# A state-space layer on one core: the first three chunks in other PSUM banks and another order, tap products shared by two engines

## The chip, the cores and the metric

The kernel runs on one core of a Trainium2 chip. The metric is device time in microseconds, the median of several executions. Lower is better. The engines are named as the profile names them: PE is TensorE, DVE is VectorE, ACT is ScalarE, POOL is GpSimd, SP is SyncE, which here only issues DMAs.

## What is computed

The cut reference, with B=4, S=1024, d_model=512, d_inner=1024, d_state=16:

```python
xr, gate = jnp.split(x @ W_in.T, 2, axis=-1)
xr = xr + t_emb[:, None, :]
xc = silu(causal_depthwise_conv(xr, W_conv, taps=4) + b_conv)
xn = (xc - mean) / sqrt(var + 1e-5) * ln_g + ln_b
Bm, Cm, dt = jnp.split(xn @ W_xproj.T, 3, axis=-1)
dt = jnp.tanh(dt @ W_dt.T + b_dt) * 0.01
Ad = 1.0 + dt * (-jnp.tanh(A_log));  Bd = Bm * minimum(norm(xn), 1.0)
h  = clip(h * Ad[:, :, None] + Bd[:, :, None] * xn_t[:, None, :], -10, 10)   # 1024 steps, in order
y  = einsum('bd,bdh->bh', C_t, h) + D * xn
out = x + y * silu(gate) @ W_out.T
```

## The kernel before

The 1024 time steps are cut into 32 chunks of T = 32. A chunk has 128 tokens (4 batches by 32 steps). The state of a step lies in one tile of 128x512: DVE makes each step with two instructions, `w` (decay times old state plus the new input, out of a PSUM bank `xb`) and `g` (the clip). PE fills `xb` by pairs of steps (`bring_pair`), and between those it does all matrix products: the input product of a later chunk, the gate product, transposes, the contraction with C, the output product. Each engine has its own list, written by hand: `one(k, ...)` is called for k = -3 to 32, and semaphores join the lists. Three steps ahead of the scan, a chunk is prepared. I call k the place in the loop, and c the chunk that is worked on; they are not the same:

- input product and tap products of chunk c at place c - 3. `in_quad` multiplies 128 channels; four of them are a quad and fill one bank of 512 columns; a chunk has two quads. An f32 matmul leaves two records in the trace, so a quad is 32 records. A tap product is one quarter of a bank (one slice of 128 channels) times one of the four convolution weights, written to SBUF (`taps`); a quad needs 16.
- conv and silu of c: additions over `taps` (quad 0 on POOL into `cv`, quad 1 on DVE into `w`), then the silu on ACT into `xc`.
- transposes of `xc` to tokens (`to_tokens`), statistics (`raw_stats`), layer norm (`normed`, `affine`), splitting into three bf16 parts (`high`, `remainder`, `middle`, `low`) and `u`: at place c - 2. SP copies the parts to `xs` (16 DMAs) and u to `uw` (16 DMAs).
- transposes back for D times xn (`to_channels`, `times_d`) and the gate product of c (two quads, silu on ACT): at place c - 1.

Places -3, -2 and -1 have no scan beside them. There PE, ACT and DVE have orders of their own: `chunk_zero`, `chunk_one`, `chunk_two`, and the first part of DVE's `one`. The scan starts with place 0. In the start the weights are also made: DVE scales the projection by ln_g and ln_b, PE sums them over the channels (`weight_sums`), and every later layer norm needs the sums.

All eight PSUM banks have names: `xb` 0 to 3, `y_ps`, `a_bank`, `b_bank`, `o_ps`. `a_bank` and `b_bank` serve many jobs in turn; `job_a` and `job_b` give each its number, and PE waits for the reader of the job before. In the start the tap products are read from: chunk 0, `b_bank` (ACT) and `y_ps` (ACT); chunk 1, `xb[0]` (ACT) and `xb[1]` (DVE); chunk 2, `b_bank` (ACT) and `y_ps` (DVE).

## Time and profile before

| | us |
|---|---|
| median of 3 runs | 1486.13 (1485.02 to 1486.96) |
| the profiled execution, its own time | 1482.81 |
| its span in the trace | 1481.0 |
| first scan step begins | 84.68 |

The profiled execution is shorter than the median of the runs by 3.3 us. Times in the rows below count from the start of its span. A row of a timeline merges instructions of one line that follow each other: its duration is that of all of them, and what stands in brackets is the idle time of the engine before the first, with what ended it.

### The profile page before, as it was taken

What the parts mean: (1) busy time and instruction counts of PE and PEld (TensorE: products, weight loads), DVE (VectorE), ACT (ScalarE), POOL (GpSimd) and SP (SyncE); (2) the same over time, 40 slices, a digit from 0 to 9 for tenths busy, and PEclk for the clock granted to TensorE, in tenths of its full rate; (3) what the DMA queues carried; (4) which work ended last, traced back from release to release, by engine and by line L of the source; (5) the groups of instructions that cost most, each with busy time, mean ns of one, the idle gap of its engine ahead of it and who ended that gap; (6) DMA issues with size and microseconds to landing.
All of it is one profiled execution on the core that took longest, in us unless ns stands there. A gap on an engine that the chain in (4) does not pass through costs nothing.

```text
span 1481.0 us, 30340 instructions
## 1 busy us (share of the span) xinstructions
PE 1406.7 (95%) x9696; PEld 859.2 (58%) x9696; DVE 1342.2 (91%) x2508; ACT 967.2 (65%) x2439; POOL 998.9 (67%) x955
## 2 busy tenths in 40 slices
PE   6589999999999999999999999999999999998884
PEld 6565656556566556656655566665556666554331
DVE  5699999999999999999999999999999999999993
ACT  5776676776667677666767766677776667775100
POOL 2246777777777877777787777777777777775212
PEclk8899999999999999999999999999999999999986
DMA  6333222333332233333323333332333332223300
GB/s 209 66 61 65 58 64 63 75 71 69 80 68 64 62 72 75 67 79 70 65 63 68 80 64 77 73 65 62 65 77 72 72 77 65 62 56 73 71 18 21
DMA packets 155783, 103.08 MB, mean 70 GB/s; under 512 B 74736, under 2 KB 142576, under 8 KB 155520
## 3 DMA queue, kind: packets, MB, share of 16 engines
q1 hardware_dynamic: 155648, 101.34, 31.7%
q8 instruction: 77, 1.26, 0.4%
q14 instruction: 58, 0.48, 0.1%
HBM read 23.71 MB, written 8.39 MB: 22 GB/s over the span
## 4 chain that ended last, share of the span: by engine, by line
PE 85%; DVE 10%; ACT 2%; issue 2%; POOL 1%; DMA 0%; POOLq 0%; SPq 0%; DVEq 0%; ACTq 0%
PE b_bank L444 23%; PE y_ps L480 15%; PE o_ps L503 15%; PE xb L465 12%; PE a_bank L444 8%; DVE w L1167 5%; PE o_ps L517 4%; DVE g L1172 3%; PE o_ps L496 2%; PE a_bank L549 2%; PE b_bank L528 1%; PE a_bank L457 1%; PE a_bank L528 1%; ACT taps L776 1%; PE o_ps L579 0%
## 5 line engine op out<-in xcount | busy, mean ns | idle before, releaser
L1167 DVE SCALAR_TENSOR_TENSOR w<-g,par,xb 128x512 f32<-128x512 f32 x1024 | 765.3, 747 | 55.5 <-PE xb L465 15.9
L1172 DVE TENSOR_SCALAR g<-w 128x512 f32<-128x512 f32 x1024 | 499.0, 487 | 25.8
L444 PEld LDWEIGHTS b_bank<-x_t,w_in_s 128*128 128x128 f32 x2944 | 348.9, 191 | 88.1 <-issue 85.7
L444 PE MATMUL b_bank<-x_t,w_in_s 128*128 128x128 f32 x2944 | 385.9, 281 | 1.7 <-ACT taps L776 0.9
L776 ACT ACTIVATE taps<-b_bank,vec_s 128x128 f32<-128x128 f32 x960 | 254.9, 418 | 59.5 <-PE b_bank L444 59.4
L480 PE MATMUL y_ps<-g,cw 128*32 128x512 f32 x2048 | 276.3, 612 | 4.1 <-DVE g L1172 3.9
L503 PE MATMUL o_ps<-w_out_s,yg 128*128 128x512 f32 x512 | 273.6, 629 | 3.4 <-POOL yg L1212 3.4
L465 PE MATMUL xb<-xs,uw 64*128 64x512 bf16 x1024 | 224.8, 436 | 19.0 <-DVE w L1167 18.8
L465 PEld LDWEIGHTS xb<-xs,uw 64*128 64x128 bf16 x1024 | 73.2, 140 | 177.8 <-issue 80.7
L1203 POOL TENSOR_TENSOR y_sum<-y_sum,d_xn 128x512 f32<-128x512 f32 x64 | 94.5, 1477 | 114.9 <-DVE w L1167 90.9
L444 PEld LDWEIGHTS a_bank<-x_t,w_in_s 128*128 128x128 f32 x1024 | 126.4, 195 | 53.0 <-issue 50.3
L444 PE MATMUL a_bank<-x_t,w_in_s 128*128 128x128 f32 x1024 | 138.8, 285 | 4.1 <-ACT d_xn L796 4.1
L503 PEld LDWEIGHTS o_ps<-w_out_s,yg 128*128 128x128 f32 x512 | 81.5, 193 | 92.0 <-issue 87.1
L248 POOL TENSOR_TENSOR cv<-taps 128x512 f32<-128x512 f32 x61 | 74.6, 1223 | 76.7 <-ACT taps L776 55.4
L297 POOL TENSOR_TENSOR x_tok<-x_tok,g_row 128x342 f32<-128x342 f32 (+1 forms) x90 | 96.2, 1068 | 42.4 <-DVE w L1167 34.0
L1212 POOL TENSOR_TENSOR yg<-y_sum,gate 128x512 f32<-128x512 f32 x64 | 89.8, 1402 | 41.2 <-DVE w L1167 31.2
L769 ACT ACTIVATE xc<-cv 128x512 f32<-128x512 f32 x61 | 68.8, 1128 | 62.0 <-POOLq L278 61.7
L301 POOL TENSOR_TENSOR x_tok<-x_tok,b_row 128x342 f32<-128x342 f32 (+1 forms) x90 | 101.2, 1125 | 11.0 <-DVE w L1167 6.3
L318 POOL TENSOR_TENSOR parts<-rem,parts 128x342 bf16<-128x342 f32 (+1 forms) x90 | 89.3, 992 | 22.6 <-DVE w L1167 13.3
L258 POOL TENSOR_TENSOR cv<-cv,taps 128x512 f32<-128x512 f32 x61 | 81.5, 1336 | 33.6 <-DVE w L1167 29.2
L309 POOL TENSOR_TENSOR rem<-x_tok,parts 128x342 f32<-128x342 f32 (+1 forms) x90 | 94.0, 1044 | 10.4 <-DVE w L1167 8.1
L266 POOL TENSOR_TENSOR cv<-cv,taps 128x256 f32<-128x256 f32 (+1 forms) x90 | 86.3, 959 | 20.9 <-DVE w L1167 12.2
(114 smaller groups left out, 1542.8 us busy)
## 6 DMA issues: line engine op xcount, KB each, us to landing
xs<-parts SPq DMA_DIRECT2D x512, 128.0 KB
x_in<-x_d SPq DMA_DIRECT2D x32, 256.0 KB
uw<-u_turned SPq DMA_DIRECT2D x512, 4.0 KB
x_res<-x_d SPq DMA_DIRECT2D x32, 256.0 KB
out_d<-o_sb SPq DMA_DIRECT2D x32, 256.0 KB
w_in_s<-w_in_d SPq DMA_DIRECT2D x4, 512.0 KB, 7.0
w_in_s<-w_in_d SPq DMA_DIRECT2D x1, 2048.0 KB, 16.7
w_out_s<-w_out_d SPq DMA_DIRECT2D x1, 2048.0 KB, 21.2
```

Of the source, the lines that this page charges most:

```text
L297: eng.tensor_tensor(row[:, cols], row[:, cols], g_flat[:, cols], ALU.mult).then_inc(ln_step, 1)
L301: eng.tensor_tensor(row[:, cols], row[:, cols], b_flat[:, cols], ALU.add).then_inc(x_ready, 1)
L309: eng.tensor_tensor(rem_row[:, third[i]], x_row[kp][:, third[i]], part_row[:, 0, third[i]], ALU.subtract).then_inc(rem_ready, 1)
L444: mm = pe.matmul(bank[:, TOK * s:TOK * s + TOK], w_in_s[:, c, col0 + chan(jh):col0 + chan(jh) + P], src[:, c, :], start=(c == 0), stop=(c ...
L465: mm = pe.matmul(xb[(2 * p + r) % XB][:, :], uw[kp][64 * r:64 * r + 64, :, p], xs[kp][64 * r:64 * r + 64, p, :], start=True, stop=True)
L480: mm = pe.matmul(y_ps[32 * c:32 * c + 32, :], cw[grp][:, 32 * s:32 * s + 32], g[:, t % RING, :], start=(r == 0), stop=(r == 3), tile_posit ...
L503: mm = pe.matmul(o_ps[:, :], yg[:, B * jh:B * jh + B, :], w_out_s[:, jh, :], start=(jh == 0), stop=(jh == NT - 1))
L776: last = act.activation(taps[quad][:, d, tap, :, HIST:HIST + T], bank[:, TOK * d:TOK * d + TOK].rearrange("p (b t) -> p b t", b=B), ACT.Co ...
L1167: dve.scalar_tensor_tensor(out=w[:, :], in0=g[:, (t - 1) % RING, :], scalar=par[kp][:, 0, t:t + 1], in1=xb[t % XB][:, :], op0=ALU.mult, op ...
L1172: dve.tensor_scalar(g[:, t % RING, :], w[:, :], LIM, -LIM, ALU.min, ALU.max).then_inc(clipped, 1)
L1203: pool.tensor_tensor(y_sum[:, :, :], y_sum[:, :, :], d_xn[kp][:, :, :].rearrange("p a (b t) -> p (a b) t", t=T)[:, :, sl], ALU.add).then_i ...
L1212: pool.tensor_tensor(yg[:, :, sl], y_sum[:, :, :], gate[kp][:, :, :].rearrange("p a (b t) -> p (a b) t", t=T)[:, :, sl], ALU.mult).then_in ...
```

## The change

The first three places get one list per engine (`start_up`). What it does:

- *Banks.* Chunk 0's quads go half to `b_bank` and half to `xb[0]`, and half to `y_ps` and half to `xb[1]`; chunk 1's to `xb[2]`, and to `xb[3]` and `xb[0]`; chunk 2's to `y_ps` and `xb[1]`. The gate product of chunk 0 goes to `xb[2]` and `xb[3]`, not to `a_bank` and `b_bank`.
- *Tap products.* ACT and DVE share three of the six quads, two slices each: both quads of chunk 0 and quad 1 of chunk 1. Quad 0 of chunk 1 and quad 1 of chunk 2 are DVE's, quad 0 of chunk 2 is ACT's. ACT has 40 and DVE 56, before 64 and 32.
- *Weights.* DVE scales them with six two-input multiplications (`weights`) instead of 32 one-input ones.
- *Order.* Input products, the gate product (`first_gate`) and x's third transpose stand earlier; the conv of chunk 2 stands ahead of the normalization of place -1 and writes quad 1 to `y_row`; the scan's first step waits for four silus and not for six. The DMAs of SP keep their order.

The diff, cut to its core:

```diff
-            if has(c, 3, NCH):
-                eng.wait_ge(silu_done, c * 2 + quad)
-            elif has(c, 1, 2):
-                eng.wait_ge(silu_done, c * 2)
+                eng.wait_ge(early_free[quad], 2 * c + 2)
+                if quad == 0 and c > 0:
+                    eng.wait_ge(silu_done, c * 2 - 1)
+                if quad == 1 and c == 1:
+                    eng.wait_ge(silu_done, 2)
             tp, step = taps[quad], conv_step[quad]
             rows = total[:, :].rearrange("p (a b t) -> p a b t", a=4, b=B)
...
                 if not (at(k, 0) and p < 2):
                     pe.wait_ge(x_used, k * T + (2 * p - 2))
+                elif p == 1:
...
+            def early_in(c, quad, banks):
+
+                for s in range(4):
+                    bank, jh = banks[s // 2], 4 * quad + s
+                    for i in range(KC):
+                        mm = pe.matmul(bank[:, TOK * s:TOK * s + TOK], w_in_s[:, i, chan(jh):chan(jh) + P], x_t[c][:, i, :],
+                                       start=(i == 0), stop=(i == KC - 1))
+                    if s % 2:
+                        mm.then_inc(early_full[quad], 1)
+
+            def start_up():
 
                 x_transpose(-3)
                 channel_rows()
                 pe.wait_ge(xt_ready, 1)
                 pe.wait_ge(first_loaded, FIRST * DMA)
-                project_in(b_bank, b_full, x_t[0], 0)
+                pe.wait_ge(rows_ready, 1)
+                early_in(0, 0, (b_bank, xb[0]))
...
-                project_in(y_ps, early_full[1], x_t[0], 1)
+                pe.wait_ge(rows_ready, 4)
+                early_in(0, 1, (y_ps, xb[1]))
                 x_transpose(-2)
                 weight_sums()
-
-            def chunk_one():
-
+                pe.wait_ge(xt_ready, 2)
+                early_in(1, 0, (xb[2], xb[2]))
+                pe.wait_ge(early_free[0], 2)
                 to_tokens(-2, 0)
                 to_tokens(-2, 1)
                 raw_stats(-2)
-                pe.wait_ge(xt_ready, 2)
-                pe.wait_ge(rows_ready, 4)
-                project_in(xb[0], early_full[0], x_t[1], 0)
-                project_in(xb[1], early_full[1], x_t[1], 1)
+                x_transpose(-1)
+                early_in(1, 1, (xb[3], xb[0]))
+                pe.wait_ge(xt_ready, 3)
+                pe.wait_ge(early_free[1], 2)
+                early_in(2, 0, (y_ps, y_ps))
+                early_in(2, 1, (xb[1], xb[1]))
+                turn_u(-2)
                 select(-1, 0)
+                pe.wait_ge(late_loaded, LATE * DMA)
+                pe.wait_ge(early_free[0], 4)
+                for s in range(4):
+                    in_quad(xb[2], first_full, x_t[0], 0, DI, s)
+                pe.wait_ge(early_free[1], 4)
+                for s in range(4):
+                    in_quad(xb[3], first_full, x_t[0], 1, DI, s)
                 to_tokens(-1, 0)
                 to_tokens(-1, 1)
                 raw_stats(-1)
...
+                pe.wait_ge(early_free[1], 6)
...
-                open_b(-1, B_GATE1)
-                for s in range(4):
-                    in_quad(b_bank, b_full, x_t[0], 1, DI, s)
                 turn_u(-1)
+                pe.wait_ge(early_free[0], 6)
...
+            def weights():
...
+                for which, dst in ((0, w_all), (1, w_shift)):
+                    scale = vec_s[:, :, V_G + which:V_G + which + 1]
+                    dve.tensor_tensor(dst[:, :, 0:NS], w_proj[:, :, 0:NS, 0], scale.to_broadcast([P, NT, NS]), ALU.mult)
+                    for kind in range(2):
+                        last = dve.tensor_tensor(dst[:, :, NS + 32 * kind:NS + 32 * kind + 32], w_proj[:, :, :, 1 + kind],
+                                                 scale.to_broadcast([P, NT, 32]), ALU.mult)
+                    last.then_inc(w_ready, 1)
...
+            def start_up():
+
+                early_taps(0, 0, xb[0], 2)
+                weights()
+                early_taps(0, 1, xb[1], 2)
+                dve.wait_ge(bias_ready, 1)
+                conv(dve, w, 0, 1)
+                dve.wait_ge(w_rows_full, 1)
+                dve.tensor_copy(w_rows[:, :, :].rearrange("p a b -> p (a b)"), o_ps[:, 0:2 * KIND]).then_inc(w_rows_ready, 1)
+                early_taps(1, 0, xb[2], 0)
+                dve.wait_ge(w_rows_ready, 1)
+                normalize(-2, 0)
+                early_taps(1, 1, xb[0], 2)
+                lows(-2, 0)
+                conv(dve, w, 1, 1)
+                early_taps(2, 1, xb[1], 0)
+                conv(dve, y_row, 2, 1)
+                normalize(-1, 1)
+                lows(-1, 1)
...
-                dve.wait_ge(silu_done, 6)
+                dve.wait_ge(silu_done, 4)
```

PE's rows before, from the weight sums to the input products of chunk 1 (L579 is the weight sums, L528 the transposes to tokens of place -2, L517 the statistics, L444 an input product):

```order
L579 MATMUL o_ps<-w_all,ones_w 128x80 x8
L579 MATMUL o_ps<-d_xn,ones_w 128x80 x8
L528 MATMUL b_bank<-ident_s,xc 128x128 x4
L528 MATMUL a_bank<-ident_s,xc 128x128 x4
L517 MATMUL o_ps<-w_all,xc 128x81 x8
L444 MATMUL xb<-x_t,w_in_s 128x128 x32
```
and now (L577 the weight sums, L587 an input product, L526 the transposes, L515 the statistics, L453 x's third transpose):

```order
L577 MATMUL o_ps<-w_all,ones_w 128x80 x8
L577 MATMUL o_ps<-d_xn,ones_w 128x80 x8
L587 MATMUL xb<-x_t,w_in_s 128x128 x16
L526 MATMUL b_bank<-ident_s,xc 128x128 x4
L526 MATMUL a_bank<-ident_s,xc 128x128 x4
L515 MATMUL o_ps<-w_all,xc 128x81 x8
L453 MATMUL a_bank<-ident_s,x_in 128x128 x4
L587 MATMUL xb<-x_t,w_in_s 128x128 x16
```
The input product of chunk 1's quad 0 (x16) has moved ahead of the transposes of place -2.

PE's rows before, up to the second pair of scan rows (L444 is an input product into `b_bank` and `y_ps`, then the gate product into `a_bank` and `b_bank`, L549 the transposes back, L465 a pair):

```order
L444 MATMUL b_bank<-x_t,w_in_s 128x128 x16
L549 MATMUL a_bank<-order_s,x_tok 128x128 x4
L444 MATMUL y_ps<-x_t,w_in_s 128x128 x16
L549 MATMUL a_bank<-order_s,x_tok 128x128 x4
L444 MATMUL a_bank<-x_t,w_in_s 128x128 x16
L465 MATMUL xb<-xs,uw 128x512 x2
L444 MATMUL b_bank<-x_t,w_in_s 128x128 x16
L556 MATMUL a_bank<-ident_b,u_parts 128x128
L465 MATMUL xb<-xs,uw 128x512 x2
```
and now (L587 the last input products, L440 the gate product, L526 and L515 tokens and statistics of place -1, L547 the transposes back, L463 a pair):

```order
L587 MATMUL y_ps<-x_t,w_in_s 128x128 x16
L587 MATMUL xb<-x_t,w_in_s 128x128 x16
L554 MATMUL a_bank<-ident_b,u_parts 128x128
L537 MATMUL a_bank<-order_s,bcd 32x32 x8
L440 MATMUL xb<-x_t,w_in_s 128x128 x32
L526 MATMUL b_bank<-ident_s,xc 128x128 x4
L526 MATMUL a_bank<-ident_s,xc 128x128 x4
L515 MATMUL o_ps<-w_all,xc 128x81 x8
L547 MATMUL a_bank<-order_s,x_tok 128x128 x8
L463 MATMUL xb<-xs,uw 128x512 x2
L554 MATMUL a_bank<-ident_b,u_parts 128x128
L463 MATMUL xb<-xs,uw 128x512 x2
```
The input products of chunk 2 have moved up to those of chunk 1, and the gate product (now x32) from both sides of the first pair to a place ahead of the transposes of place -1.

DVE's rows before, from the tap products of place -2 to the start of the normalization of place -1 (L340 is low, L248 to L276 a conv, L1054 the start of the normalization):

```order
L1094 TENSOR_SCALAR taps<-xb,vec_s 128x4x32 x16
L340 TENSOR_TENSOR parts<-rem,parts 128x512 x2
L248 TENSOR_TENSOR w<-taps 128x512
L258 TENSOR_TENSOR w<-w,taps 128x512
L266 TENSOR_TENSOR w<-w,taps 128x512
L229 COPY taps<-taps 128x64x3
L276 TENSOR_TENSOR w<-w,conv_bias 128x512
L1054 SCALAR_TENSOR_TENSOR bcd_part<-w_rows,raw 128x80
```
and now (L336 low, L244 to L272 a conv, L1083 tap products):

```order
L336 TENSOR_TENSOR parts<-rem,parts 128x512 x2
L244 TENSOR_TENSOR w<-taps 128x512
L254 TENSOR_TENSOR w<-w,taps 128x512
L262 TENSOR_TENSOR w<-w,taps 128x512
L226 COPY taps<-taps 128x64x3
L272 TENSOR_TENSOR w<-w,conv_bias 128x512
L1083 TENSOR_SCALAR taps<-xb,vec_s 128x4x32 x16
L244 TENSOR_TENSOR y_row<-taps 128x512
L254 TENSOR_TENSOR y_row<-y_row,taps 128x512
L262 TENSOR_TENSOR y_row<-y_row,taps 128x512
L226 COPY taps<-taps 128x64x3
L272 TENSOR_TENSOR y_row<-y_row,conv_bias 128x512
```
Sixteen tap products and the conv of chunk 2 have moved ahead of the normalization of place -1, out of its middle.

## Rows read from the trace of the kernel before

**Rows 1.** The page: busy time by engine, and the chain that ended last.

```profile
PE 1406.7 (95%) x9696; PEld 859.2 (58%) x9696; DVE 1342.2 (91%) x2508; ACT 967.2 (65%) x2439; POOL 998.9 (67%) x955
...
PE 85%; DVE 10%; ACT 2%; issue 2%; POOL 1%; DMA 0%; POOLq 0%; SPq 0%; DVEq 0%; ACTq 0%
```

**Rows 2.** TensorE's timeline: start, duration (us), engine, line, tiles, count, idle before.

```profile
26.40 3.70 PE L579 MATMUL o_ps<-w_all,ones_w 128*128 128x80 f32 x16 [5.48 <-DVE d_xn L1126]
...
33.31 1.06 PE L528 MATMUL b_bank<-ident_s,xc 128*128 128x128 f32 x4
...
34.82 1.91 PE L517 MATMUL o_ps<-w_all,xc 128*128 128x81 f32 x16
...
58.62 1.08 PE L528 MATMUL b_bank<-ident_s,xc 128*128 128x128 f32 x4 [6.82 <-ACT xc L769]
...
77.81 5.99 PE L444 MATMUL a_bank<-x_t,w_in_s 128*128 128x128 f32 x32 [1.73 <-ACT d_xn L796]
...
84.10 3.84 PE L444 MATMUL b_bank<-x_t,w_in_s 128*128 128x128 f32 x32
```

**Rows 3.** Windows of TensorE: length, busy, granted clock, DMA share, GB/s.

```profile
23.00:25.00 2.00, 0.00 (x0) 0.84 1.01 428
...
31.00:33.00 2.00, 2.00 (x11) 0.50 0.10 38
```

**Rows 4.** VectorE's timeline of the start, columns as in rows 2.

```profile
16.83 0.51 DVE L1120 COPY gate<-o_ps 128x256 f32<-128x256 f32 x1 [4.21 <-PE o_ps L593]
...
19.39 1.16 DVE L1126 TENSOR_SCALAR w_all<-gate,vec_s 128x64 f32<-128x64 f32 x1
...
37.11 0.30 DVE L1054 SCALAR_TENSOR_TENSOR bcd_part<-w_rows,raw 128x80 f32<-128x80 f32 x1 [3.23 <-ACT raw L831]
...
45.93 4.22 DVE L1094 TENSOR_SCALAR taps<-xb,vec_s 128x128 f32<-128x128 f32 x16
50.07 1.28 DVE L340 TENSOR_TENSOR parts<-rem,parts 128x512 bf16<-128x512 f32 x2
...
76.34 0.80 DVE L248 TENSOR_TENSOR w<-taps 128x512 f32<-128x512 f32 x1
77.17 1.56 DVE L258 TENSOR_TENSOR w<-w,taps 128x512 f32<-128x512 f32 x1
...
80.46 0.68 DVE L276 TENSOR_TENSOR w<-w,conv_bias 128x512 f32<-128x512 f32 x1
...
84.68 0.75 DVE L1167 SCALAR_TENSOR_TENSOR w<-g,par,xb 128x512 f32<-128x512 f32 x1 [0.33 <-issue]
...
88.48 0.75 DVE L1167 SCALAR_TENSOR_TENSOR w<-g,par,xb 128x512 f32<-128x512 f32 x1 [1.35 <-PE xb L465]
```

**Rows 5.** GpSimd's timeline of the start, columns as in rows 2.

```profile
19.33 1.16 POOL L248 TENSOR_TENSOR cv<-taps 128x512 f32<-128x512 f32 x1 [14.04 <-ACT taps L776]
...
23.37 1.05 POOL L276 TENSOR_TENSOR cv<-cv,conv_bias 128x512 f32<-128x512 f32 x1
...
49.95 3.05 POOL L258 TENSOR_TENSOR cv<-cv,taps 128x512 f32<-128x512 f32 x1
```

**Rows 6.** ScalarE's timeline of the start, columns as in rows 2.

```profile
44.46 4.23 ACT L776 ACTIVATE taps<-xb,vec_s 128x128 f32<-128x128 f32 x16
...
49.74 1.28 ACT L880 ACT_TABLE_LOAD   x1
...
57.39 1.08 ACT L769 ACTIVATE xc<-w 128x512 f32<-128x512 f32 x1
...
76.54 1.12 ACT L796 ACTIVATE d_xn<-a_bank,vec_s 128x128 f32<-128x128 f32 x4
```

**Rows 7.** SyncE's DMA issues in the timeline, and ident_s's in the DMA view (KB, us to landing).

```profile
42.37 13.16 SPq L368 DMA_DIRECT2D xs<-parts  x16
...
55.58 8.41 SPq L379 DMA_DIRECT2D uw<-u_turned  x10
...
ident_s<-ident_d SPq DMA_DIRECT2D x1, 64.0 KB, 2.8
```

More of the change, by code:

```diff
@@ L785, in taps_of @@
                 act.wait_ge(taps_free[quad], k + 4)
-                tap_products(k, quad, b_bank, b_free)
+                for d in range(4):
+                    for tap in range(TAPS):
+                        last = act.activation(taps[quad][:, d, tap, :, HIST:HIST + T],
+                                              b_bank[:, TOK * d:TOK * d + TOK].rearrange("p (b t) -> p b t", b=B),
+                                              ACT.Copy, scale=vec_s[:, 4 * quad + d, tap:tap + 1])
+                last.then_inc(b_free, 1)
             def times_d(k, np_, h):
@@ L885, in decays, with early_taps, first_gate @@
                 act.sem_inc(a_free, 1)
-            def chunk_zero():
+            def early_taps(c, quad, bank, hi):
+                act.wait_ge(early_full[quad], 2 * c + hi // 2)
+                act.wait_ge(taps_free[quad], c + 1)
+                for d in range(hi):
+                    for tap in range(TAPS):
+                        last = act.activation(taps[quad][:, d, tap, :, HIST:HIST + T],
+                                              bank[:, TOK * d:TOK * d + TOK].rearrange("p (b t) -> p b t", b=B),
+                                              ACT.Copy, scale=vec_s[:, 4 * quad + d, tap:tap + 1])
+                last.then_inc(early_free[quad], hi // 2)
+            def first_gate(quad, bank):
+                act.wait_ge(first_full, quad + 1)
+                act.activation(gate[0][:, 4 * quad:4 * quad + 4, :].rearrange("p a b -> p (a b)"), bank[:, :],
+                               ACT.Silu).then_inc(first_gates, 1)
+            def start_up():
                 x_out(-3, 0)
@@ L952, in one @@
+                times_d(-1, 0, 0)
+                high(-1, 1, 1)
+                x_norm(-1)
+                times_d(-1, 0, 1)
+                middle(-1)
+                silu(2, 0, cv)
+                silu(2, 1, y_row)
+                u_rows(-1, 1)
+            def one(k, kp, k3):
+                if not has(k, 0, NCH):
+                    if at(k, -3):
+                        start_up()
                     return
@@ L1085, in make_u, with early_taps @@
                                       ALU.subtract).then_inc(u_split, 1)
-            def tap_products(k):
-                bank = xb[1] if k == -2 else y_ps
-                dve.wait_ge(early_full[1], k + 4)
-                dve.wait_ge(taps_free[1], k + 4)
-                for d in range(4):
+            def early_taps(c, quad, bank, lo):
+                dve.wait_ge(early_full[quad], 2 * c + 2)
+                dve.wait_ge(taps_free[quad], c + 1)
+                for d in range(lo, 4):
                     for tap in range(TAPS):
-                        last = dve.tensor_scalar(taps[1][:, d, tap, :, HIST:HIST + T],
+                        last = dve.tensor_scalar(taps[quad][:, d, tap, :, HIST:HIST + T],
@@ new lines, in normalize, with lows @@
+            def normalize(k, kp):
+                project(k, kp, 0)
+                for piece in range(3):
+                    variance(k, piece)
+                project(k, kp, 1)
+                affine(dve, k, kp, 0)
+                affine(dve, k, kp, 1)
+                remainder(dve, k, kp, 0)
+                remainder(dve, k, kp, 1)
+                for piece in range(5):
+                    make_u(k, kp, piece)
+            def lows(k, kp):
+                low(dve, k, kp, 0)
+                low(dve, k, kp, 1)
```

194 lines of the change are left out of this document (53 added, 141 removed).

## The prediction

> **What bounds the kernel now.** I read the page first [rows 1]: TensorE is busy for 95% of the span and carries 85% of the chain that ended last, so in the 32 scanned chunks nothing but TensorE's own work counts. The change touches none of that. It touches what comes before the first scan step, so the timeline of TensorE there comes next [rows 2]. The reader is to see the times that cut the start into stages: the weight sums (L579) begin at 26.40 after 5.48 us of idling; the first transposed xc (L528, place -2) begins at 33.31; that of place -1 at 58.62; the gate product (L444) at 77.81. The clock windows [rows 3] say that the granted clock, after TensorE had stopped at 20.9, was 0.84 on average from 23 to 25 us and still 0.50 from 31 to 33, while the weight sums ran: the lower of its two levels, 1.2 GHz in place of 2.4. VectorE's timeline [rows 4] has the end of the start: its first scan step is at 84.68, and the third waits 1.35 us, because 32 records of the gate product (84.10, 3.84 us) stand ahead of the second pair. The timelines of GpSimd [rows 5], ScalarE [rows 6] and the DMA issues of SyncE [rows 7] show what runs beside it. Since TensorE has no slack later, each us by which the scan starts earlier should come off the end.
>
> **The change in four stages.** The sum is made against the profiled execution's own time, 1482.81 us (span 1481.0). The median of the runs is 1486.13, 3.3 us more, and I carry that offset along unchanged.
>
> *Stage A, to the transposes of place -2 (33.31 before).* Thirty-two scalings become six broadcast multiplications. Before, they and the copy ran from 16.83 until TensorE's wait for them ends at 26.40 [rows 2, 4], partly because single ones of 64 elements took 1.16 us instead of about 0.25 while GpSimd's additions ran [rows 4, 5]. Now VectorE first makes 8 tap products, half of the 4.22 us of 16, from 14.8 to 16.9; the copy takes 0.51, so the six begin at 17.4. Six such operations are not in the trace; they hold 1280 elements per partition. The nearest row, an addition of 512 elements in 0.68 (L276), makes 1.7 us of them, so 19.1 undisturbed. The other bound: GpSimd's five conv operations now start when the last tap product ends, at 17.0, and take 5.1 us as before (19.33 to 24.42 [rows 5]); if each multiplication waits for one, the last ends at 22.9. I take 21.5, nearer to the second, since single-source operations were already held up there. TensorE is free at 20.9. The gap falls from 5.48 to 0.6 us, so I expect no fall of the clock, and the 32 records of the weight sums take twice the 1.91 of 16 records at full clock, 3.8 us, not 6.9. Moved ahead of the transposes is the input product of chunk 1 (32 records, 3.84): 21.5 + 3.8 + 3.8 = 29.2. Stage A gives -4.1, with bounds -4.8 (TensorE never waits: 28.5) and -2.8 (30.5).
>
> *Stage B, from there to the transposes of place -1 (25.3 before).* VectorE makes 16 tap products (4.2 us) while TensorE transposes and sums; ScalarE has its first copies and one more 512-element copy of x_t in that time, for which I take 0.7 (bounds 0 and the 1.12 of four 128-element scalings [rows 6]). Before, the norm was ready 11.15 us into the stage (44.46 less 33.31). GpSimd's conv now runs beside VectorE's affine additions, and an addition beside it took 1.56 instead of 0.7 [rows 4]: 0 to 2.6 us over three, I take 1.5. So the norm comes at 13.35. Then ScalarE: before, 16 tap products and two casts took 5.28 (44.46 to 49.74), with 8 it is 3.2; table load 1.28; the decay and u_turned operations about 0.8; 16 tap products of chunk 2, 4.2; table load 1.28; two silus 2.0 (1.08 a piece, overlapping). Together 12.8. The stage ends at 26.1, which is +0.8; VectorE's own list (u, 8 products, two lows, conv, 16 products) ends within half a us of that, so the cover of either is thin. I count +0.7, bounds -0.8 and +1.8. What it buys is that chunk 2's tap products and both gate products (twice 3.84 on TensorE, which has nothing else to do here) are done when it ends.
>
> *Stage C, from there to the first scan step (26.06 before).* Before, it held 16 tap products on each of two engines, then the gate product at 77.81 in 5.99 us at a falling clock, and then the first pair. Now VectorE is the bound: the conv of chunk 2, 4.8 us as before (76.34 to 81.14 [rows 4]) with a bound of 6.4 if all its parts alternate with GpSimd; I take 5.6. It starts 0.2 before the stage. Then the normalization of place -1: in place -2 this took 37.11 to 51.35, 14.24 us, less the 4.22 of tap products and 1.28 of a table load that now passes under the conv: 8.75. Two groups of four d_xn scalings stand in ScalarE's list in front of what VectorE waits for: 2.2. Sum 5.6 + 8.75 + 2.2 - 0.2 = 16.35. Stage C gives -9.7, bounds -10.9 and -8.9.
>
> *Stage D, the first steps.* The wait of 1.35 us at the third step goes. But TensorE has nothing to do for most of stage C, and starts the scan at the lower clock. The price of one such start is in [rows 2]: 32 records took 5.99 at 77.81 and 3.84 at 84.10, so 2.15. Stage D costs +0.8, bounds -0.9 and +2.3. The two silus of chunk 2 now run after the first step instead of before it; step one doesn't need them, the next transposes do, and the pair of step four is queued behind those.
>
> Sum: -4.1 + 0.7 - 9.7 + 0.8 = -12.3. The scan starts at 84.68 - 13.1 = 71.6. From 1482.81 this is 1470.5, and with the 3.3 of the median **1473.8**.
>
> Nothing moves on SyncE's queue, but its work shrinks less than the rest. The second set of parts is ready at 29.2 + 13.35 + 3.2 = 45.8; ten of the sixteen copies of xs follow at 0.82 each (13.16 over 16 [rows 7]), to 54.0, then the 16 of uw in 12.32, to 66.3, and landing, for which I take ident_s's 2.8: 69.1. The first pair needs it at 71. It is hidden by 2 us only.
>
> **A rule weighed.** The row: a scaling of 64 elements took 1.16 beside a GpSimd addition that took 1.16 [rows 4, 5], and an addition with two inputs 1.56. The Trainium skill (SBUF — State Buffer, section "Who interferes with whom") says that an operation of VectorE with two inputs in SBUF contends with a GpSimd operation that reads SBUF, and that the second to issue fully blocks. The rule speaks against the change, which turns one-input scalings into two-input multiplications. By it every one of the six could wait for a whole GpSimd operation; the undisturbed row would give stage A -4.8, the rule -2.8.
>
> **The rivals.**
> 1. *GpSimd holds VectorE each time.* Six multiplications, the affine additions and the last conv each wait for one GpSimd operation: A -2.8, B +1.8, C -8.9, D +0.8, together -9.1, so 1477.0. For it: the 1.56 row. Against: the 4.8 of that same conv, and two lows in 1.28 at 50.07 with GpSimd in an addition. Chance 0.22. It is the time that the skill's rule above would give if it struck everywhere.
> 2. *The clock falls in the short gap.* The weight sums take 6.9 and what follows pays a cold start: 3.1 + 2.15 = +5.3, so 1479.1. For it: once low, the clock was still at 0.50 after five us of these sums [rows 3]. Against: after the stop at 20.9 it had not fallen for good before 23 [rows 3], and the gap is now 0.6. Chance 0.17.
> 3. *The copies of xs and uw are late* by as much again as their slack: 1476 or so. Chance 0.08.
> 4. *The gain is given back in the first chunk:* the transposes queue behind the late silus and the scan loses there what it won. From -12.3 this needs 9 us or more, to 1483 and up. Chance 0.05.
> 5. *Slower.* ScalarE and VectorE now make products of one quad side by side into one tile. If reading two banks at once or writing one tile doubles a product (0.26 to 0.52), VectorE's 56 products, all of them on the bound, cost 14.6 us more: 1488.4. It decides from 0.22 us per product. Against: 16 products on each engine ran side by side from 44.46 and 45.93 in 4.23 and 4.22, though into two tiles. Chance 0.04.
>
> My forecast has 0.44, with its own range 1471 to 1476.5.
>
> **How the numbers follow.** 1473.8 is the likeliest. The range takes in rivals 1 to 3 and the upper bounds of the stages: 1470.5 to 1480. Faster by over 0.2% (3 us, about what a measurement can tell) are the forecast and rivals 1 to 3, 0.91; the fourth is 0.05, the fifth 0.04.
>
> **What would show it.** In the profile after: weight sums start near 21.5 and end by 25.5 at a clock of 1.00; the transposes of the first chunk near 29, of the second near 55; the first scan step near 71.6; the step-three wait gone, the granted clock below 1.00 in the first steps; VectorE without long idle from 29 on; the later chunks as long as before. I would be wrong if one of the first three transposes waits for a bank, if tap products take more than 0.26 us, or if the first pair waits for uw.

## The result and the profile after

The kernel takes **1477.84 us** (median of 5 runs, 1477.54 to 1479.47), before beside it 1486.13 (5 runs, 1485.02 to 1487.13). The ratio is **0.9948, interval 0.9937 to 0.996**: 8.3 us faster. The forecast was 1473.8 with a range of 1470.5 to 1480. Three of its four stages came out within half a us. The first gave a loss in place of a gain, and an offset between the profiled run and the median, which I had carried along, closed by chance: had the offset held, the stages as measured would have given 1480.7, above the range.

The profiled execution took 1477.81 (span 1476.0), 5.0 less than that of before. The page answers to [rows 1]. TensorE's work is the same; 24 tap products have moved from ScalarE to VectorE, 6.8 us less on the one and 4.7 more on the other.

```profile
PE 1404.4 (95%) x9696; PEld 857.8 (58%) x9696; DVE 1346.9 (91%) x2506; ACT 960.4 (65%) x2415; POOL 997.6 (68%) x955
...
PE 86%; DVE 10%; issue 2%; ACT 2%; DMA 0%; POOL 0%; POOLq 0%; SPq 0%; DVEq 0%; ACTq 0%
```

TensorE's timeline after, against [rows 2]: weight sums (L577), the input product moved behind them (L587), the transposes of places -2 and -1 (L526), and the start of the scan.

```profile
8.03 1.12 PE L453 MATMUL a_bank<-ident_s,x_in 128*128 128x128 f32 x4 [8.03 <-DMA vec_s<-vec_d]
...
24.77 2.01 PE L577 MATMUL o_ps<-w_all,ones_w 128*128 128x80 f32 x16 [2.26 <-DVE d_xn L1098]
26.62 3.56 PE L577 MATMUL o_ps<-d_xn,ones_w 128*128 128x80 f32 x16
29.97 5.46 PE L587 MATMUL xb<-x_t,w_in_s 128*128 128x128 f32 x32
35.27 0.60 PE L526 MATMUL b_bank<-ident_s,xc 128*128 128x128 f32 x4
...
61.34 0.63 PE L526 MATMUL b_bank<-ident_s,xc 128*128 128x128 f32 x4 [1.88 <-ACT xc L767]
...
73.65 1.11 PE L547 MATMUL a_bank<-order_s,x_tok 128*128 128x128 f32 x4 [9.07 <-ACT d_xn L789]
74.70 0.65 PE L463 MATMUL xb<-xs,uw 64*128 64x512 bf16 x2
...
80.87 1.08 PE L526 MATMUL b_bank<-ident_s,xc 128*128 128x128 f32 x4 [3.36 <-ACT xc L767]
```

The transposes of place -2 come at 35.27, not at 29.2 as forecast and not even at 33.31 as before. The clock windows (length; busy us of PE, its weight loads, DVE, ACT, POOL; granted clock; DMA share; GB/s) show half of why, as [rows 3] did:

```profile
23.00:25.00 2.00, 0.23 (x2) 0.23 (x3) 2.00 (x4) 1.89 (x3) 1.41 (x2) 1.00 0.91 371
25.00:27.00 2.00, 2.00 (x19) 2.00 (x18) 1.90 (x8) 0.64 (x1) 0.00 (x0) 0.92 0.29 121
27.00:29.00 2.00, 2.00 (x11) 2.00 (x11) 1.93 (x4) 0.00 (x0) 0.00 (x0) 0.50 0.29 120
...
33.00:35.00 2.00, 2.00 (x18) 2.00 (x17) 0.00 (x0) 0.00 (x0) 0.00 (x0) 0.88 0.00 0
```

VectorE and GpSimd show the other half (against [rows 4] and [rows 5]). The six multiplications (19.05 to 24.72) stand beside GpSimd's conv and take 5.67 us; alone they take 2.2 (experiment 2):

```profile
19.05 0.98 DVE L1096 TENSOR_TENSOR w_all<-gate,vec_s 128x128 f32<-128x128 f32 x1
19.95 1.84 DVE L1098 TENSOR_TENSOR w_all<-gate,vec_s 128x256 f32<-128x256 f32 x2
21.71 1.26 DVE L1096 TENSOR_TENSOR d_xn<-gate,vec_s 128x128 f32<-128x128 f32 x1
22.90 1.82 DVE L1098 TENSOR_TENSOR d_xn<-gate,vec_s 128x256 f32<-128x256 f32 x2
...
60.55 1.54 DVE L244 TENSOR_TENSOR y_row<-taps 128x512 f32<-128x512 f32 x1
...
67.27 0.30 DVE L1044 SCALAR_TENSOR_TENSOR bcd_part<-w_rows,raw 128x80 f32<-128x80 f32 x1 [0.16 <-DVE y_row L272]
...
78.19 0.74 DVE L1170 SCALAR_TENSOR_TENSOR w<-g,par,xb 128x512 f32<-128x512 f32 x1
...
83.50 0.75 DVE L1170 SCALAR_TENSOR_TENSOR w<-g,par,xb 128x512 f32<-128x512 f32 x1 [0.38 <-PE xb L463]
86.29 0.27 DVE L1031 TENSOR_SCALAR var<-raw,square 128x1 f32<-128x1 f32 x1 [0.79 <-ACT raw L824]
```

```profile
18.78 1.11 POOL L244 TENSOR_TENSOR cv<-taps 128x512 f32<-128x512 f32 x1 [13.49 <-DVE taps L1083]
19.96 1.51 POOL L254 TENSOR_TENSOR cv<-cv,taps 128x512 f32<-128x512 f32 x1
21.61 1.21 POOL L262 TENSOR_TENSOR cv<-cv,taps 128x512 f32<-128x512 f32 x1
```

The copies of uw, against [rows 7]: 57.38 plus 14.31 is 71.7, and the first pair goes at 74.70, right behind the transposes back and without a wait of its own. They were hidden.

```profile
57.38 14.31 SPq L375 DMA_DIRECT2D uw<-u_turned  x16
```

| stage, us | before | forecast | after |
|---|---|---|---|
| A, to the transposes of place -2 | 33.31 | 29.2 | 35.27 |
| B, to those of place -1 | 25.31 | 26.0 | 26.07 |
| C, to the first scan step | 26.06 | 16.35 | 16.85 |
| first chunk (step 1 to step 1) | 42.3 | 43.1 | 43.3 |

The second chunk takes 43.7 and the later ones 43.0 in both, so what is lost or won by 121.5 us (127.0 before) stays, but for 0.4 us of the 5.4.

The first chunk is 1.0 longer, and not because of its start: in its first 15 us VectorE waits 1.17 us (0.38 and 0.79), before 1.35. The rest is one wait at its 21st step:

```profile
98.02 3.50 PE L440 MATMUL b_bank<-x_t,w_in_s 128*128 128x128 f32 x16 [0.96 <-ACT taps L776]
...
105.58 0.75 DVE L1170 SCALAR_TENSOR_TENSOR w<-g,par,xb 128x512 f32<-128x512 f32 x1 [1.01 <-PE xb L463]
```

```profile
99.00:101.00 2.00, 2.00 (x11) 2.00 (x11) 1.86 (x5) 1.97 (x8) 1.55 (x3) 0.50 0.11 6
```

Sixteen records of an input product took 3.50 us where before took 2.05, because the granted clock had fallen again behind idle times of 0.62 and 0.96 us. Before kept it at 1.00 behind 0.70 and 0.88. Of the fourteen traces of this case only this one and that of experiment 4 lose the clock at this place.

### The profile page after: what moved, and what is told of

Same layout as the page of the kernel before. It is cut to its first block, busy times and chain, and to the rows that moved or that the text cites. A ratio compares the mean times of both kernels' runs of the same rounds, so it can differ in the third digit from the quotient of the medians.

```text
span 1476.0 us, 30315 instructions
## 1 busy us (share of the span) xinstructions
PE 1404.4 (95%) x9696; PEld 857.8 (58%) x9696; DVE 1346.9 (91%) x2506; ACT 960.4 (65%) x2415; POOL 997.6 (68%) x955
## 4 chain that ended last, share of the span: by engine, by line
PE 86%; DVE 10%; issue 2%; ACT 2%; DMA 0%; POOL 0%; POOLq 0%; SPq 0%; DVEq 0%; ACTq 0%
PE b_bank L440 23%; PE y_ps L478 15%; PE o_ps L501 15%; PE xb L463 12%; PE a_bank L440 8%; DVE w L1170 5%; PE o_ps L515 4%; DVE g L1175 3%; PE o_ps L494 2%; PE a_bank L547 2%; PE b_bank L526 1%; PE a_bank L453 1%; PE a_bank L526 1%; ACT taps L776 1%; DVE taps L1083 1%
## 5 line engine op out<-in xcount | busy, mean ns | idle before, releaser
L440 PEld LDWEIGHTS b_bank<-x_t,w_in_s 128*128 128x128 f32 x2848 | 339.3, 192 | 86.9 <-issue 84.5
L440 PE MATMUL b_bank<-x_t,w_in_s 128*128 128x128 f32 x2848 | 376.0, 282 | 1.0 <-ACT taps L776 1.0
L776 ACT ACTIVATE taps<-b_bank,vec_s 128x128 f32<-128x128 f32 x928 | 246.4, 418 | 57.2 <-PE b_bank L440 57.2
L463 PE MATMUL xb<-xs,uw 64*128 64x512 bf16 x1024 | 225.3, 437 | 20.9 <-DVE w L1170 20.8
L463 PEld LDWEIGHTS xb<-xs,uw 64*128 64x128 bf16 x1024 | 73.3, 140 | 180.4 <-issue 79.2
L440 PEld LDWEIGHTS a_bank<-x_t,w_in_s 128*128 128x128 f32 x992 | 120.9, 192 | 50.9 <-issue 48.2
L440 PE MATMUL a_bank<-x_t,w_in_s 128*128 128x128 f32 x992 | 133.1, 282 | 2.4 <-ACT d_xn L789 2.4
L1218 POOL TENSOR_TENSOR yg<-y_sum,gate 128x512 f32<-128x512 f32 x64 | 89.6, 1401 | 41.2 <-DVE w L1170 34.3
L244 POOL TENSOR_TENSOR cv<-taps 128x512 f32<-128x512 f32 x61 | 74.5, 1221 | 56.9 <-DVE taps L1083 28.9
```

Of the source, the lines that this page charges most:

```text
L440: mm = pe.matmul(bank[:, TOK * s:TOK * s + TOK], w_in_s[:, c, col0 + chan(jh):col0 + chan(jh) + P], src[:, c, :], start=(c == 0), stop=(c ...
L463: mm = pe.matmul(xb[(2 * p + r) % XB][:, :], uw[kp][64 * r:64 * r + 64, :, p], xs[kp][64 * r:64 * r + 64, p, :], start=True, stop=True)
L776: last = act.activation(taps[quad][:, d, tap, :, HIST:HIST + T], b_bank[:, TOK * d:TOK * d + TOK].rearrange("p (b t) -> p b t", b=B), ACT. ...
L1218: pool.tensor_tensor(yg[:, :, sl], y_sum[:, :, :], gate[kp][:, :, :].rearrange("p a (b t) -> p (a b) t", t=T)[:, :, sl], ALU.mult).then_in ...
```

## The experiments

All twelve were timed beside runs of before, four or five runs each, eleven for experiments 4 and 5. Intervals of the ratios are about ±0.0014, 2 us either way (±0.001 for those two), so differences between kernels below that are read from the traces, one of each kernel.

**1. The input product ahead of the weight sums** (`e1`), so that TensorE has work while the six multiplications run.

```
-                weight_sums()
                 pe.wait_ge(xt_ready, 2)
                 early_in(1, 0, (xb[2], xb[2]))
+                weight_sums()
```

> The changed kernel with one edit: TensorE's input product of chunk 1 stands ahead of the weight sums instead of behind them. Theory 1 (the gap of 2.3 us ahead of the weight sums let the clock fall, and 64 records behind it took 10.5 us instead of 7.5): the product fills the gap from 23.2 to 26.9, the sums follow from 26.9 to 30.6 at a granted clock of 1.00, the transposes of place -2 begin near 30.8 instead of 35.3, the scan starts near 73.7, the median falls by about 4.5 us to 1473. Theory 2 (the clock does not matter, the six scalings beside GpSimd set the time): the sums can't start before 24.7 and nothing else changes in their place, TensorE does the same work, so the transposes come at most 1 us earlier and the median stays within 1 us of 1477.8.

Measured: 1473.5, ratio 0.9921 (0.9908 to 0.9935). The multiplications still take 5.7 us (18.27 to 23.95), but TensorE's gap is 0.69, the clock stays at 1.00 and the transposes come at 30.37, 4.9 us earlier:

```profile
22.41 3.84 PE L587 MATMUL xb<-x_t,w_in_s 128*128 128x128 f32 x32 [0.69 <-ACT x_t L829]
26.09 1.91 PE L577 MATMUL o_ps<-w_all,ones_w 128*128 128x80 f32 x16
...
30.37 0.63 PE L526 MATMUL b_bank<-ident_s,xc 128*128 128x128 f32 x4 [0.58 <-ACT xc L767]
```

**2. GpSimd's first conv waits for the scalings** (`e2`), the other cause alone.

```
             pool.wait_ge(second_loaded, SECOND * DMA)
+            pool.wait_ge(w_ready, 2)
```

> The changed kernel with one edit: GpSimd's first conv waits until the scaled weights are ready. Theory 1 (the six multiplications took 5.7 us because each waited for a GpSimd operation): they now take about 2 us, end near 21, the weight sums start right behind the transposes of x at 22.5 with no gap, run at full clock, the transposes of place -2 begin near 30 instead of 35.3, and the median falls by about 5 us to 1473. GpSimd's conv ends some 2 to 3 us later, still ahead of the second silu. Theory 2 (the six are slow by themselves, by their broadcast operand or strides): they take 5.7 us again, and the median stays at 1477.8 or rises a little.

Measured: 1472.21, ratio 0.9913 (0.9899 to 0.9926). The same six take 2.2 us alone:

```profile
18.78 0.33 DVE L1096 TENSOR_TENSOR w_all<-gate,vec_s 128x128 f32<-128x128 f32 x1
19.03 0.90 DVE L1098 TENSOR_TENSOR w_all<-gate,vec_s 128x256 f32<-128x256 f32 x2
19.84 0.32 DVE L1096 TENSOR_TENSOR d_xn<-gate,vec_s 128x128 f32<-128x128 f32 x1
20.07 0.92 DVE L1098 TENSOR_TENSOR d_xn<-gate,vec_s 128x256 f32<-128x256 f32 x2
```

The sums follow at 22.07 without a gap, and the transposes come at 29.86.

**3. Both** (`e3`).

> After, with both repairs: GpSimd's first conv waits until the six scalings are done, and the input product of chunk 1 stands ahead of the weight sums. Theory 1 (contention and the clock are two links of one chain, and either repair alone already brings the transposes of place -2 to about 30.1, where they wait for ScalarE's xc): nothing adds up. Scalings 2.2 us, clock 1.00, transposes at 29.9 to 30.4, still waiting for xc, first scan step at 72.5 to 73, median 1471.5 to 1473.5. Rival (the two are separate costs that add): another 2 us or more off, transposes at 28 or earlier, median 1470 or less.

Measured: 1472.91, ratio 0.991 (0.9895 to 0.9926); transposes at 30.04, scan at 73.3. Nothing adds up: contention and clock are links of one chain. Either repair removes the clock's fall. The transposes then wait 0.58 and 0.48 us for ScalarE's xc in experiments 1 and 2, and in experiment 3 TensorE comes to them without idling. The scan starts 0.5 us later than in experiment 2 (72.9 there), but the span is 1473.0 against 1470.0: the first chunk takes 45.3 us against 43.8, and the second 43.7 against 42.7. VectorE's waits in the first 15 us of the scan are:

```profile
78.66 0.75 DVE L1170 SCALAR_TENSOR_TENSOR w<-g,par,xb 128x512 f32<-128x512 f32 x1 [0.39 <-PE xb L463]
...
82.49 0.27 DVE L1031 TENSOR_SCALAR var<-raw,square 128x1 f32<-128x1 f32 x1 [1.84 <-ACT raw L824]
...
83.73 0.75 DVE L1170 SCALAR_TENSOR_TENSOR w<-g,par,xb 128x512 f32<-128x512 f32 x1 [0.51 <-PE xb L463]
...
87.84 0.75 DVE L1170 SCALAR_TENSOR_TENSOR w<-g,par,xb 128x512 f32<-128x512 f32 x1 [1.57 <-PE xb L463]
```

That is 4.3 us of waiting, where experiment 2 has 3.2 and after 1.2. Experiments 2 and 3 both start the scan at clock 0.50; it is back at 1.00 at 84 us in experiment 2 and at 87 in experiment 3.

The second chunk's difference comes from later on. Late in the first chunk TensorE waits 2.36 to 2.41 us for ScalarE's d_xn, in every one of the fourteen traces. In eleven, that of experiment 3 among them, the clock fell behind it; in experiments 2, 6 and 7 it stayed at 1.00, VectorE's waits at steps 29, 31 and 35 are missing, and the second chunk takes 42.7. After first, experiment 2 last:

```profile
110.47 1.16 PE L440 MATMUL a_bank<-x_t,w_in_s 128*128 128x128 f32 x8 [2.41 <-ACT d_xn L789]
...
113.00:115.00 2.00, 2.00 (x10) 1.24 (x7) 1.90 (x4) 1.16 (x2) 0.69 (x1) 0.50 0.00 0
...
106.20 1.16 PE L440 MATMUL a_bank<-x_t,w_in_s 128*128 128x128 f32 x8 [2.40 <-ACT d_xn L789]
...
107.00:109.00 2.00, 2.00 (x17) 0.81 (x16) 1.86 (x5) 1.97 (x3) 0.79 (x1) 1.00 0.00 0
```

Why the same idle time keeps the clock in one trace and loses it in another stays open. It makes a single trace 1 to 2 us longer or shorter, so a difference of that size between two traces is by itself no effect of an edit.

**4. The 32 old scalings in after** (`e4`), and **5. the six new ones in before** (`e5`): the weights' part undone, and done alone.

```
-                for which, dst in ((0, w_all), (1, w_shift)):
-                    scale = vec_s[:, :, V_G + which:V_G + which + 1]
-                    dve.tensor_tensor(dst[:, :, 0:NS], w_proj[:, :, 0:NS, 0], scale.to_broadcast([P, NT, NS]), ALU.mult)
...
+                            for jh in range(NT):
+                                scale = vec_s[:, jh, V_G + which:V_G + which + 1]
+                                dve.tensor_scalar(dst[:, jh, 0:NS], w_proj[:, jh, 0:NS, 0], scale, None, ALU.mult)
```

> The changed kernel with the 32 one-input scalings put back for the six two-input ones. If the six are worth what stage A assumed, the scalings again take about 9 us, the sums start near 28 after a gap of over 5 us, at the lower clock, and the transposes of place -2 begin near 40: the median rises by 4 to 5 us to 1482 or more. If the six gain nothing beside GpSimd (each held for a whole operation), the scalings end near 25 as now and the median stays at 1477.8.

> The kernel before with the six multiplications alone. GpSimd's first conv starts only at 19.3 there, so the six run alone from 17.4 and end near 19.5; the weight sums start at 21 behind x's transposes at full clock and end near 25. The transposes of place -2 then wait for the second silu, near 29.5 to 30.5, instead of 33.3. If nothing else is lost: -3 us. But TensorE idles ahead of those transposes, the clock falls, and transposes and statistics at the lower clock give back 1 to 3. I expect a median of 1483 to 1486. The rival (the six are slow by themselves) has them end at 23 and the median at 1484 to 1486 too, but with the row of the six at over 5 us.

Measured: 1484.45 (0.9985, 0.9976 to 0.9994) for the undoing, 6.6 above after, and 1483.66 (0.9986, 0.9976 to 0.9995) for the six alone in before, 2.6 us below it. In stage A the two agree. With the old scalings in after they run to 26.98, the sums run at the lower clock, and the transposes come at 38.50, 3.2 later. In before the six take 2.2 us, as no conv runs beside them yet, and the transposes come 3.1 us earlier. But there TensorE has nothing to do ahead of the transposes, and works on at the lower clock:

```profile
30.23 1.09 PE L528 MATMUL b_bank<-ident_s,xc 128*128 128x128 f32 x4 [5.36 <-ACT xc L769]
...
31.96 3.54 PE L517 MATMUL o_ps<-w_all,xc 128*128 128x81 f32 x16
...
64.09 6.33 PE L444 MATMUL b_bank<-x_t,w_in_s 128*128 128x128 f32 x32 [0.78 <-ACT x_t L836]
```

These two took 1.91 and 3.81 before. The scan then starts at 85.4, later than the 84.68 of before: what stage A won is given back. In after the moved input product stands in that gap. That it is what makes the short scalings pay is argued from this, as no run moved the product alone. Of the 6.6 us of experiment 4, 3.2 are stage A's; another 2.7 are its first chunk (46.0 us against 43.3), with the clock low until 94.

**6. The conv of chunk 2 behind the first remainder** (`e7`), and **7. GpSimd's conv of chunk 2 behind VectorE's** (`e12`): two ways to part the two convs in stage C.

```
                 remainder(dve, k, kp, 0)
+                if at(k, -1):
+                    conv(dve, y_row, 2, 1)
                 remainder(dve, k, kp, 1)
...
-                conv(dve, y_row, 2, 1)
```

```
                 elif has(k, -3, -1):
+                    if at(k, -1):
+                        pool.wait_ge(conv_done[1], 3)
                     conv(pool, cv, k + 3, 0)
```

> After, with VectorE's conv of chunk 2 moved behind the normalization's affine and first remainder operations of place -1, so that it no longer runs beside GpSimd's conv and fills the 1.44 us for which VectorE waits there. Theory 1 (stage C is bound by VectorE, and 3.4 of the conv's 6.6 us are waiting for GpSimd): the conv takes 3.2 to 3.6 us, first scan step 3 to 4.5 us earlier, at 73.7 to 75.2, unless uw (landed at 71.7) holds the first pair; median 1473.5 to 1475. Rival (the contention only moves: VectorE's first normalization operations now run beside GpSimd and ScalarE's chain bounds the stage): first scan step at 76.5 or later, median 1476.5 or more.

> After, with one wait added: GpSimd starts its conv of chunk 2 only when VectorE has finished its own. VectorE's conv then runs alone, in the time in which it waits for the raw statistics of place -1 anyway. Theory 1 (two engines' additions in SBUF hold each other up, and what VectorE's conv does at 60.5 to 67.1 delays the normalization): VectorE's five operations take 3.2 us in place of 6.6, first scan step 2 to 3.5 us earlier, at 74.7 to 76.2, first chunk 43 to 44, median 1475 to 1476.5. Rival (the waiting only changes place, since GpSimd's conv now runs beside the affine additions, as in the run with the conv moved behind them the gain was 1.2 and not 4): affine additions of 1.0 to 1.5 us and a first scan step at 77 or later, median 1477 or more.

Measured: 1475.27 (0.993, 0.9916 to 0.9943) and 1475.56 (0.9927, 0.9913 to 0.9941). In both each addition of the conv takes 0.69 in place of 1.54, as theory 1 said, but stage C is only 0.9 and 1.6 us shorter (scan at 77.0 in both), as the rivals said. The medians lie below the rivals' times (1476.5 and 1477 or more); by the traces, 1.1 us of that is the second chunk, shorter in these two as told under experiment 3. In the first, VectorE then waits for the raw statistics and later holds up its own remainder:

```profile
64.16 1.11 DVE L1044 SCALAR_TENSOR_TENSOR bcd_part<-w_rows,raw 128x80 f32<-128x80 f32 x1 [3.92 <-ACT raw L824]
...
71.01 0.69 DVE L244 TENSOR_TENSOR y_row<-taps 128x512 f32<-128x512 f32 x1
```

In the second, ScalarE's chain (statistics, table load) binds, and the waiting moves to the short and the affine operations that now run beside GpSimd:

```profile
66.79 1.07 DVE L1051 SCALAR_TENSOR_TENSOR bcd<-bcd_part,rstd,w_rows 128x80 f32<-128x80 f32 x1
...
68.76 1.35 DVE L323 TENSOR_TENSOR x_tok<-x_tok,b_row 128x512 f32<-128x512 f32 x1
```

**8. and 9. Matmuls that nobody reads, in TensorE's idle 9.07 us** (`e6`, `e13`): 48, 8 and 16 of them, then 26, 8, 8 and 8.

```
+            def keep_busy(n):
+                for i in range(n):
+                    pe.matmul(y_ps[:, 0:TOK], w_in_s[:, i % KC, chan(0):chan(0) + P], x_t[0][:, i % KC, :], start=True, stop=True)
...
                 raw_stats(-1)
+                pe.wait_ge(early_free[0], 6)
+                keep_busy(48)
                 to_channels(-1, 0, 0)
+                keep_busy(8)
...
```

> After, with 72 matmuls of 128 columns whose result nobody reads added to TensorE in its idle time of stage C (48 behind the raw statistics of place -1, 8 between the two transposes back, 16 behind turn_u), so that TensorE reaches the scan without its idle 9.07 us. Theory 1 (the first chunk takes 43.3 us and not 42.3 because TensorE starts it at granted clock 0.50): clock 1.00 from 65 to 85, the transposes at 80.87 and the raw statistics at 83.32 take 0.60 and 1.9 in place of 1.08 and 2.65, first scan step unchanged at 78.2 within 0.5, first chunk 42.3 to 42.6, median 1476.5 to 1477.3. Rival (the first chunk is bound by the late silus of ScalarE, not by TensorE's clock): the first chunk stays at 43.2 or more, median 1477.6 to 1478.5. Third: the added matmuls stand in the way of the transposes back, scan start 79 or later, median over 1478.5.

> After, with the added matmuls cut to what fits the idle time (a matmul of f32 is two records, so the 48 of the run before took 10.9 us and stood 2.7 us in the way): 26 behind the raw statistics, 8 between the two transposes back, 8 behind the first pair, 8 behind turn_u. Theory 1 (the first chunk pays 1 to 2 us for its cold start, 43.3 against 41.2 in the run with the matmuls that were too many): first scan step 78.0 to 78.6, clock 1.00 from 65 to 90, first chunk 41.2 to 41.8, median 1475.5 to 1476.5. Rival (that chunk was short only because its step one came late, with ScalarE's work for it already done): first chunk 43 or more, median 1477.5 or more.

Measured: 1477.52 (0.994, 0.9926 to 0.9953) and 1474.66 (0.9925, 0.9912 to 0.9939). The first was sized wrongly: one f32 matmul is two records, so 48 lasted 10.92 us and the scan started at 80.9. At clock 1.00 its first chunk took 41.2 and won back 2.1 of the 2.7 lost; 1.0 of that is after's wait at step 21, which it doesn't have. The second started at 77.7 with the clock up, but TensorE was idle for 1.79 us before the transposes at 80.38 (ScalarE's xc), the clock fell to 0.50 at 81, and the chunk took 43.5. So theory 1, which asked for a clock of 1.00 up to 90, was not put to the test; the waits at the start, 1.68 for raw and 0.51, are those of a cold start. Its median is 3.2 below that of after, but its trace only 0.3 shorter, so what that gain comes from is not shown.

**10. The gate products back to their old place** (`e10`), ahead of and behind the first pair, in y_ps and o_ps.

```
-                    in_quad(xb[2], first_full, x_t[0], 0, DI, s)
...
+                for s in range(4):
+                    in_quad(y_ps, first_full, x_t[0], 0, DI, s)
                 bring_pair(0, 0, 0)
```

> After, with the gate products of chunk 0 put back to where before had them: the first right ahead of the first pair, the second between the first and the second pair (into y_ps and o_ps, since the scan needs the banks that after uses), their silus behind those of xc. Theory 1 (moving the gate ahead is what takes the gate product off the path to the scan): the product takes 4.5 to 6 us from 74.7 on at granted clock 0.50, the first pair comes at about 80, first scan step at 80.7 to 82, and the third step waits again by 1 to 5 us for the pair behind the second product; median 1481 to 1484. Rival (the product would have fitted into TensorE's idle time and most of it is won back, because TensorE then starts the scan at the higher clock): median 1477.5 to 1480.

Measured: 1479.43, ratio 0.9952 (0.9939 to 0.9966), 1.6 above after. The path is as theory 1 has it:

```profile
74.99 5.57 PE L440 MATMUL y_ps<-x_t,w_in_s 128*128 128x128 f32 x32
```

The scan starts at 81.4, 3.2 later (0.4 of it from before stage C), and the wait of 1.35 us at step three is back. The time is the rival's, and 1.6 us is inside the noise. The rival's mechanism is not shown: these products do bring the clock back to 1.00 at 79 us, before the scan, but VectorE waits no less at the start than in after (1.35 against 1.17). The first chunk takes 42.3 and not 43.3 because after's 1.01 at step 21 is missing. So moving the gate ahead was worth about 3 us on the path, and what came back is the late fall of the clock in after's trace.

**11. Three together** (`e14`): experiment 2, experiment 7, and 16, 6, 8 and 8 matmuls; and **12.** (`e16`) the same with 16, 14, 6, 6 and 8, the last between the second pair and the transposes of chunk 0.

> After, with three things together: GpSimd's first conv behind the six scalings, its conv of chunk 2 behind VectorE's, and matmuls without a reader (16, 6, 8 and 8) in TensorE's idle places of stage C. Theory 1 (three separate costs that add): 5.3 off the transposes of place -2, 2 to 3.5 off stage C, 1 to 2 off the first chunk: first scan step at 69.5 to 71, first chunk 41.5 to 42.5, median 1467 to 1469.5. Rival (uw, which lands about 31 us behind the second set of parts, at 66 to 67, or ScalarE's chain holds the first pair; or the first chunk takes back what comes earlier, as in the run with both repairs, 45.3): median 1470.5 or more.

> As the run with three things together, but the added matmuls are laid out by its trace: 16 behind the raw statistics, 14 between the two transposes back (there TensorE was idle for 2.49 us and the granted clock fell to 0.51), 6 behind the first pair, 6 behind turn_u, and 8 between the second pair and the transposes of chunk 0. Theory 1 (the step-three wait of 1.52 us came from the added matmuls that ran at the lower clock ahead of the second pair): clock 1.00 from 57 to 85, no wait at step three, first scan step at 70, first chunk 41.2 to 41.8, median 1468 to 1469.3. Rival (VectorE and ScalarE set the first chunk, and TensorE's clock there is worth nothing more): first chunk 42.3 or more, median 1469.6 to 1471.

Measured: 1469.86 (0.9901, 0.9886 to 0.9916) and **1468.28 (0.988, 0.9864 to 0.9897)**, with the scan starting at 70.0 and 70.7. The first median lies between the two theories' ranges, the second in theory 1's. In `e14` an idle time of 2.49 us between the transposes back dropped the clock to 0.51, and step three waited 1.52. In `e16` that idle time is 0.71, and from 57 to 81 us the clock is 1.00:

```profile
66.14 0.66 PE L547 MATMUL a_bank<-order_s,x_tok 128*128 128x128 f32 x4 [0.71 <-ACT d_xn L800]
67.85 0.44 PE L463 MATMUL xb<-xs,uw 64*128 64x512 bf16 x2 [1.05 <-DMA uw<-u_turned]
```

No step waits in the first 36 us of the scan, which is theory 1. Yet the chunk takes 42.3, which is the rival's number, since VectorE waits late in it. That is TensorE's clock again, and not VectorE or ScalarE alone: it fell to 0.50 from 101 to 107 us, behind the idle time of 2.36 for d_xn.

```profile
100.65 2.07 PE L440 MATMUL a_bank<-x_t,w_in_s 128*128 128x128 f32 x8 [2.36 <-ACT d_xn L800]
...
107.63 0.75 DVE L1181 SCALAR_TENSOR_TENSOR w<-g,par,xb 128x512 f32<-128x512 f32 x1 [1.75 <-PE xb L463]
```

So a clock of 1.00 at the start removes the waits there (4.3 us in experiment 3, 3.2 in experiment 2), and part comes back late in the chunk. What the added matmuls alone are worth is not separated: no run has the two waits without them, and the 1.6 us between `e14` and `e16` are inside the noise. The copies of uw now set the first pair: the next us would have to come from them. `e16` beats after by 9.6 us and the runs of before beside it by 18.6.

## Why the prediction was right in time and where it was wrong

- **Bound and stages: right.** Nothing after the first chunk changed; what is won by its end stays.
- **Stage A: wrong, +2.0 for -4.1.** Two steps of it failed. *"I take 21.5":* the six ended at 24.7. Their start was 1.6 late, 0.9 of it because vec_s landed at 8.03 and not 7.11 (7.10 to 8.37 over all traces, so this is chance), and they took 5.67 for the 4.1 I had allowed; the upper bound, with every one of them held up, had 5.5. *"The gap falls to 0.6 us, so I expect no fall of the clock":* the gap was 2.26, the clock fell at 27, and the sums and the product lasted 5.2 and 5.46 for 3.8 and 3.84. In all that is 2.9 us more; 1.6, 1.6 and 2.9 make up the miss of 6.1. Rivals 1 and 2 both happened here. They are one chain: experiment 1 removes the second and leaves the first, experiment 2 removes the first and the second goes with it, experiment 3 adds nothing.
- **The rule I weighed.** The rows: 5.67 us beside GpSimd, 2.2 without. The Trainium skill (SBUF — State Buffer, section "Who interferes with whom") has it that an operation of VectorE with two inputs in SBUF contends with a GpSimd one that reads SBUF; the trace agrees, for the six, the convs (1.54 against 0.69) and the affine additions (1.35 against 0.69). I had set it between its row and the undisturbed one; it should have been taken whole, since GpSimd's conv was certain to stand there.
- **Stage B: right,** +0.8 for +0.7: the norm was ready 13.1 us into the stage (13.35 forecast), and ScalarE took 12.9 from there (12.8).
- **Stage C: right in mechanism,** -9.2 for -9.7: VectorE's conv took 6.6 and not 5.6, above its bound of 6.4 and again because of GpSimd, but began 0.8 ahead of the stage and not 0.2; the normalization with the d_xn groups took 10.9, as forecast (8.75 and 2.2). Experiments 6 and 7 bound what that costs at 1 to 2 us, since ScalarE's chain is close behind. The gate ahead is about 3 of the 9.2 (experiment 10).
- **Stage D: right in sign and size by luck.** The step-three wait went and the scan did start at clock 0.50, but that cost 1.17 us of waiting and not 2.15; the two together would have given -0.2. The +1.0 is the wait of 1.01 at step 21, behind a second fall of the clock that was not forecast. The transposes behind the late silus waited 3.36, as foreseen.
- **Offset: did not carry.** The sum of the stages gives -5.4 and the traces -5.0. The medians differ by 8.3, because the profiled run of before lay 3.3 below its median and that of after (1477.81) lies on its own. With the stages as they were, the method would have said 1480.7, above the range; without the offset, 1477.4. So the time fell into the range in part by luck.
- **Rivals 3 and 5: false.** No pair waited for uw until the scan started 8 us earlier, in `e14` and `e16` (0.23 and 1.05). Products of one quad by two engines side by side took 2.16 for 8, 0.27 each. **Rival 4** happened in small: 1.0 in after, 3.0 in experiment 3, 3.7 in experiment 4.

## What to carry to other kernels

Before work is moved under an idle engine, look at who else reads SBUF in that stretch: what VectorE gains by merging small operations it can lose to one GpSimd operation after another, and ordering the two cost nothing in experiment 2, where GpSimd had slack. A short gap of TensorE is not free when what follows is on the path; the cheapest repair is to put ready work into it. Work that nobody reads can hold the clock too (`e16`), but each filler must be sized by its records. And a single profiled time can lie 3 us from the median, and a single trace can keep or lose the clock behind the same gap: where the effect is of that size, sum the stages against a median, and look for the rows that make a chunk longer before crediting an edit.
